# A graph network of two layers: an extra column from the SBUF table, SyncE's column in two halves

**Profile.** How to read it: one execution, slowest core, us unless ns; L and a number is a source line. 1 busy time by engine, 2 the same in 40 slices (tenths; PEclk the granted TensorE clock), 3 DMA queues, 4 the chain that set the end, 5 groups by cost and what they waited for, 6 DMA issues and landing times. The chain is left out here.

```text
span 3919.7 us, 98345 instructions
## 1 busy us (share of the span) xinstructions
PE 2464.9 (63%) x15223; PEld 2202.5 (56%) x15223; DVE 1822.5 (46%) x8268; ACT 1611.6 (41%) x8430; POOL 2867.7 (73%) x3023
## 2 busy tenths in 40 slices
PE   5777777767776777676744565555555555554555
PEld 5766666666766666666634454444444444443454
DVE  4445544554455445544543444444444434444443
ACT  2333333333333333333334455445545544554452
POOL 4777777777777777777747777777777777777774
PEclk8878778878777777788865556556555655655566
DMA  7444444444444444444422222222222222222221
GB/s 185 116 114 119 119 121 114 118 119 121 114 116 119 121 116 116 119 122 116 116 65 57 63 61 61 66 61 61 63 63 61 60 64 62 60 62 63 59 60 47
DMA packets 206298, 356.72 MB, mean 91 GB/s; under 512 B 76699, under 2 KB 84646, under 8 KB 205589
## 3 DMA queue, kind: packets, MB, share of 16 engines
q0 software_dynamic: 96320, 197.46, 19.9%
q10 hardware_dynamic: 58798, 104.82, 9.2%
q1 hardware_dynamic: 50470, 48.43, 4.1%
HBM read 324.84 MB, written 25.60 MB: 89 GB/s over the span
## 5 line engine op out<-in xcount | busy, mean ns | idle before, releaser
L585 POOL DMA_INDIRECT both_got<-table,both_idx x3010 | 2843.1, 945 | 996.1 <-issue 880.2
L761 PE MATMUL both_window<-both_hot,both_got 128*128 128x64 f32 x3128 | 667.2, 388 | 744.8 <-DVE sums L789 320.1
L761 PEld LDWEIGHTS both_window<-both_hot,both_got 128*128 128x128 f32 x3128 | 623.9, 297 | 811.1 <-DVE both_hot L772 473.8
L696 ACT COPY both_cols_t<-table_t 128x1 f32 x6144 | 653.3, 187 | 367.2 <-issue 363.1
L729 ACT ACTIVATE both_msg<-both_msg 128x512 f32<-128x512 f32 x391 | 246.2, 630 | 916.1 <-DVE both_msg L782 905.9
L761 PE MATMUL both_window<-both_hot,both_msg 128*128 128x64 f32 x3128 | 463.3, 298 | 247.6 <-issue 179.0
L782 DVE TENSOR_TENSOR both_msg<-both_ps_p,both_got 128x512 f32<-128x512 f32 x391 | 269.8, 690 | 725.4 <-DMA both_got<-table,both_idx 517.5
L761 PEld LDWEIGHTS both_window<-both_hot,both_msg 128*128 128x128 f32 x3128 | 443.3, 219 | 277.7 <-issue 203.1
L742 PE MATMUL both_ps_p<-wm,both_eaT 128*128 128x128 f32 x3128 | 505.7, 315 | 0.0
L696 DVE COPY both_cols_t<-table_t 128x1 f32 x3072 | 368.7, 154 | 235.4 <-issue 232.8
L742 PEld LDWEIGHTS both_ps_p<-wm,both_eaT 128*128 128x128 f32 x3128 | 473.8, 231 | 0.0
(11 more groups left out here) (135 smaller groups left out, 2174.3 us busy)
## 6 DMA issues: line engine op xcount, KB each, us to landing
both_ea<-in_edge_attr ACTq DMA_DIRECT2D x390, 256.0 KB
both_single<-table SPq DMA_DIRECT2D x5888, 0.5 KB
both_got<-table,both_idx POOLq DMA_INDIRECT x3010
xb<-in_x SPq DMA_DIRECT2D x24, 256.0 KB, 6.6
table<-tb SPq DMA_DIRECT2D x24, 256.0 KB, 3.6
both_xb<-in_x SPq DMA_DIRECT2D x24, 256.0 KB
x_dram<-both_x SPq DMA_DIRECT2D x24, 256.0 KB
table<-both_u SPq DMA_DIRECT2D x24, 256.0 KB
```

The source lines that it names most:

```text
L585: pool.indirect_dma_start(out=got[:, s, j, :], out_offset=None, in_=table, in_offset=bass.IndirectOffsetOnAxis(ap=idx[:, s, j:j + 1], axis ...
L696: copied = act.copy(to, row_of) if eng is act else dve.tensor_copy(to, row_of)
L761: last = pe.matmul(win_sum[k % 2], rows, hot[:, k % 4, j, :], start=(j == 0), stop=(j == J - 1))
```

**Old kernel.**

| | before |
|---|---|
| time, median of 3 runs (lowest to highest) | 3924.97 us (3924.61 to 3925.42) |
| time of the profiled execution | 3922.27 us |
| span of the profiled execution | 3919.7 us |
| GpSimd busy | 2867.7 us (73%) |
| TensorE busy | 2464.9 us (63%) |
| VectorE busy | 1822.5 us (46%) |
| ScalarE busy | 1611.6 us (41%) |
| mean granted clock of TensorE, share of full speed | 0.693 |

**Task.**

```python
edge_index = stack([src, dst])
x = layernorm(x + L0(x, edge_index, edge_attr_128))
x = layernorm(x + L1(x, edge_index))

def L0(x, ...):                       # D = 128
    msg = relu(concat([x[src], edge_attr]) @ W_msg + b_msg)
    mean = segment_sum(msg, dst) / maximum(counts, 1)
    h = concat([x, mean]) @ W_upd + b_upd
    return relu(layernorm(h) * gamma + beta + x)

def L1(x, ...):
    hW = gelu(layernorm(x) * g1 + b1) @ W_conv
    agg = segment_sum(hW[src] * dinv[src] * dinv[dst], dst)      # with self loops
    f = layernorm(x + agg + b_conv) * g2 + b2
    return x + gelu(gelu(f @ W1 + b1) @ W2 + b2)
```

**Modification.** In layer 1 four columns, not three, of each 16th group come from the table in SBUF, through two column buffers instead of three. SyncE's column now belongs to the group in the middle of each 16, and is handed over in two halves of 64 rows. The node numbers that registers are loaded from are put in SBUF once (those of SyncE's column early in layer 0, those of the four columns late in layer 0), and SyncE's loads of them during layer 1 are gone. ScalarE copies the sums of a node batch in place of VectorE, except for the last batch. The address of the window of sums is loaded into a register in another form.

```diff
-COLS = 3
-BUFS = 3
+COLS = 4
+BUFS = 2
 CHUNK = 8
 CHUNKS = P // CHUNK
 OWN_GROUPS = GROUPS // PACE
 SP_ROWS = P // PACE
 EARLY = 3
+SHIFT = PACE // 2
+HALF = P // 2
...
-        xs_sp = sb("xs_sp", [1, OWN_GROUPS, P], I32)
+        xs = sb("xs", [1 + COLS, OWN_GROUPS, P], I32)
...
-                xs = sb(L + "xs", [1, COLS, P], I32, ph)
                 cols_t = sb(L + "cols_t", [P, BUFS, P], F32, ph)
-                xs_in = [sem(f"xs_in{c}") for c in range(COLS)]
...
-                single_in, single_ok, single_put = [sem(f"single_in{r}") for r in range(4)], sem("single_ok"), sem("single_put")
+                half_in = [[sem(f"half_in{h}{r}") for r in range(2)] for h in range(2)]
+                half_put = [sem(f"half_put{h}") for h in range(2)]
                 numbers_in = sem("numbers_in")
 
             def has_single(k):
 
-                return by_sp and k % PACE == PACE - 1 and 1 <= k // PACE < OWN_GROUPS
+                return by_sp and k % PACE == PACE - 1 - SHIFT and k // PACE >= 1
+
+            def single_count(i, k):
+
+                return own_group(i, k)
...
-                return dve if n % COLS == COLS - 1 else act
+                return dve if n % 8 in (1, 4, 6) else act
...
+            def numbers(eng, rows, column, group):
+
+                at = src[0:OWN_GROUPS * PACE * GROUP].rearrange(
+                    "(a m g p j) -> g j a m p", a=1, g=PACE, p=P, j=J)[group, column]
+                with nc.allow_non_contiguous_dma("the indices of columns that Pool leaves out"):
+                    eng.dma_start(xs[rows:rows + 1], at).then_inc(numbers_in, 16)
+
             def load_numbers(i, k):
 
-                if layer == 0 and not is_loop(i) and k == 4:
-                    numbers = src[0:OWN_GROUPS * PACE * GROUP].rearrange(
-                        "(a m g p j) -> g j a m p", a=1, g=PACE, p=P, j=J)[PACE - 1]
-                    with nc.allow_non_contiguous_dma("the indices of single columns"):
-                        sp.dma_start(xs_sp[:], numbers[0]).then_inc(numbers_in, 16)
+                if layer == 0 and not is_loop(i) and k == (OWN_GROUPS - 1) * PACE + SHIFT:
+                    for c in range(COLS):
+                        numbers(sp, 1 + c, J - COLS + c, PACE - 1)
 
             def fetch_single(i, k):
 
-                if not is_loop(i) and not 1 <= k // PACE < OWN_GROUPS:
+                m, first = own_group(i, k + SHIFT), SP_ROWS * ((k + SHIFT) % PACE)
+                if not is_loop(i) and not 1 <= m < OWN_GROUPS:
                     return
-                m, first = own_group(i, k), SP_ROWS * (k % PACE)
-                if layer == 0 and not is_loop(i) and k == PACE:
+                if layer == 0 and not is_loop(i) and k + SHIFT == PACE:
+                    numbers(sp, 0, 0, PACE - 1 - SHIFT)
                     sp.wait_ge(numbers_in, 16)
-                at = xs_sp[0:1, bass.ds(m, 1), first:first + SP_ROWS].rearrange("a m r -> a (m r)")
+                at = xs[0:1, bass.ds(m, 1), first:first + SP_ROWS].rearrange("a m r -> a (m r)")
                 nodes = nc.values_load_multi_w_load_instructions(
                     at, engines=[sp.engine], min_val=0, max_val=N - 1,
                     skip_runtime_bounds_check_because="the indices are those of nodes")[1]
-                if first == 0 and (is_loop(i) or k >= 2 * PACE):
-                    sp.wait_ge(single_put, m - 1)
+                h = first // HALF
+                if first % HALF == 0 and (is_loop(i) or m >= 2):
+                    sp.wait_ge(half_put[h], m - 1)
                 for r, node in enumerate(nodes):
-                    sp.dma_start(single[first + r:first + r + 1, :], table[bass.ds(node, 1), :]).then_inc(single_in[r % 4], 16)
-                if k % PACE == PACE - 1:
-                    for r in range(4):
-                        sp.wait_ge(single_in[r], m * (16 * P // 4))
-                    sp.sem_inc(single_ok, 1)
-
-            def put_single(i, k):
+                    sp.dma_start(single[first + r:first + r + 1, :], table[bass.ds(node, 1), :]
+                                 ).then_inc(half_in[h][r % 2], 16)
+
+            def put_half(h, i, k):
 
                 if not has_single(k):
                     return
-                act.wait_ge(single_ok, own_group(i, k))
+                m, rows = single_count(i, k), slice(h * HALF, (h + 1) * HALF)
+                for r in range(2):
+                    act.wait_ge(half_in[h][r], m * (16 * HALF // 2))
                 after(act, turn_act, got_used, se.done(i, k - SLOTS))
-                act.copy(got[:, k % SLOTS, 0, :], single[:]).then_inc(single_put, 1)
-
-            def load_column(m, c):
-
-                first = (m * PACE + PACE - 1) * GROUP
-                at = src[bass.ds(first, GROUP)].rearrange("(a p j) -> j a p", a=1, j=J)[J - COLS + c]
-                with nc.allow_non_contiguous_dma("the indices of one column"):
-                    sp.dma_start(xs[:, c, :], at).then_inc(xs_in[c], 16)
-
-            def first_columns():
-                for c in range(COLS):
-                    load_column(0, c)
-
-            def next_column(i, k):
-
-                c = complete(k)
-                if c is None or not is_loop(i) and k // PACE >= OWN_GROUPS - 1:
-                    return
-                m = own_group(i, k)
-                sp.wait_ge(filled_act, m * COLS + (c + 1))
-                sp.wait_ge(filled_dve, m * COLS + (c + 1))
-                load_column(m + 1, c)
+                act.copy(got[rows, k % SLOTS, 0, :], single[rows, :]).then_inc(half_put[h], 1)
...
-                        after(eng, turn, xs_in[c], (m + 1) * 16)
                         if is_loop(i) or k // PACE * COLS + c >= BUFS:
                             after(eng, turn, col_t, m * COLS + (c + 1 - BUFS))
                     first = n % CHUNKS * CHUNK
+                    at = xs[1 + c:2 + c, bass.ds(m, 1), first:first + CHUNK].rearrange("a m r -> a (m r)")
                     nodes = nc.values_load_multi_w_load_instructions(
-                        xs[0:1, c, first:first + CHUNK], engines=[eng.engine], min_val=0, max_val=N - 1,
+                        at, engines=[eng.engine], min_val=0, max_val=N - 1,
                         skip_runtime_bounds_check_because="the indices are those of nodes")[1]
                     for r, node in enumerate(nodes):
                         to = cols_t[:, c % BUFS, first + r:first + r + 1]
...
-                first = dve.value_load(base_i[0:1, bass.ds(se.item(i, k), 1)], min_val=0, max_val=N)
+                first, = nc.values_load_multi_w_load_instructions(
+                    base_i[0:1, bass.ds(se.item(i, k), 1)], engines=[dve.engine], min_val=0, max_val=N,
+                    skip_runtime_bounds_check_because="the bases are those of nodes or N")[1]
...
-                    stages["sp"] = [(-2, next_column)]
...
-                stages["sp"] = stages["sp"] + [(0, load_numbers), (-EARLY, fetch_single)]
-                stages["act"] = [(-2, put_single)] + stages["act"]
-            return stages, gathers_end, flushed, counted, seg_ok, first_columns
+                stages["sp"] = stages["sp"] + [(-EARLY, fetch_single), (0, load_numbers)]
+                stages["act"] = [(-3, lambda i, k: put_half(0, i, k)),
+                                 (-1, lambda i, k: put_half(1, i, k))] + stages["act"]
...
+            def copy_sums(eng, i, k):
+                if eng is not copier(i, k):
+                    return
+                part = part_of(i, k)
+                summed(eng, turn_dve if eng is dve else turn_act, i, k, flushed)
+                st.reuse(eng, c["pa"], i, k, 1)
+                to, sums_of = aS[:, :, 0:part], nodes_of(sums, st.item(i, k), part)
+                (dve.tensor_copy(to, sums_of) if eng is dve else act.copy(to, sums_of)).then_inc(c["aS"], 1)
...
+                    "act": [(-3, copy_x), (0, copy_counts), (0, lambda i, k: copy_sums(act, i, k)), (3, lambda i, k: norm_root(0, i, k)),
...
+            def add_bias(i, k):
+                part = part_of(i, k)
                 dve.wait_ge(e["x_in"], st.done(i, k, 16))
...
+        def copier(i, k):
+
+            return dve if not is_loop(i) and k == BATCHES - 1 else act
...
-                        if own is not None:
-                            first_columns()
                         weights()
                         run_together(sp, stages["sp"], nodes["sp"])
                         ended()
+                        if layer == 0:
+                            sp.wait_ge(numbers_in, 16 * (1 + COLS))
```

More of the change, by code:

```diff
@@ L754, in segment @@
                     if has_single(k):
-                        pe.wait_ge(single_put, own_group(i, k))
+                        for h in range(2):
+                            pe.wait_ge(half_put[h], single_count(i, k))
                 se.reuse(pe, flushed, i, k, 2)
@@ L778, in add @@
                 if has_single(k):
-                    dve.wait_ge(single_put, own_group(i, k))
```

(65 more changed lines are left out.)

**Effect.** Faster: a run takes 0.98% less time than it did.

| | before | after |
|---|---|---|
| time, median (lowest to highest) of 4 runs each | 3924.95 us (3924.61 to 3925.42) | 3885.4 us (3882.35 to 3890.82) |
| ratio | | 0.9902, 95% interval 0.9888 to 0.9915 |
| time and span of the profiled execution | 3922.27 and 3919.7 us | 3883.74 and 3879.8 us |
| busy: GpSimd, TensorE, VectorE, ScalarE | 2867.7, 2464.9, 1822.5, 1611.6 us | 2843.3, 2515.2, 1955.7, 1829.7 us |
| mean granted clock of TensorE | 0.693 | 0.698 |

What follows compares the result with a forecast made beforehand. GpSimd's gathers were taken to bound the edge part of both layers. From 3,925 us, minus 30 for fewer gathers, minus 10 for waits, plus 2 for number loads gave 3,887 us, range 3,874 to 3,906.

Steps and rivals of the forecast that it cites:

- 24 gathers fewer, 30 us: Layer 1, GpSimd: one more column per 16th group from SBUF removes 24 gathers of 1.249 us pitch, saving 30 us.
- SyncE held layer 1 back, 10 us of the 12 lost: Layer 1: SyncE's 77.1 us cycle exceeds GpSimd's 75; relieving it wins back 10 of 12 us lost to waits.
- Why SyncE's queue was overfull: Layer 1: number loads, two transfers and one buffer's wait fill SyncE's cycle; preloaded numbers and halves bring it to 71 us.
- ScalarE takes the extra work in its waits: Layer 1: 10.3 us more column copies per cycle, plus the sums' copy, fit into ScalarE's 12.6 us wait for statistics.
- the strongest rival: Layer 1: ScalarE's waits stay, its cycle grows from 75 to 81 us, delaying GpSimd 140 us, near 4,065; slower 0.07.
- The number loads late in layer 0, +2 us: Near the end of layer 0: four loads of 3,072 scattered numbers may cost some 2 us.
- Layer 0 gains nothing: Layer 0: its gathers already run at pitch, so no gain there.

**Why the prediction held, and where its steps were off.**

The main cause: GpSimd issues one gather every 1.249 us and bounds both layers, and the change takes 24 gathers from it in layer 1, 30 of the 39.6 us gained. Of the rest, 10.5 us are waits that GpSimd had in layer 1 because SyncE's queue was overfull, and 1.5 us are gathers that got shorter, less up to 5 us that the moved loads of node numbers cost at the end of layer 0. The forecast was 3,887 us, the time is 3885.4 us. That it came within 2 us is in part luck, as two misses have opposite signs: the loads cost more than was forecast, and the start, the tail and the shorter gathers gave what no term held.

- **24 gathers fewer, 30 us.** Right. With SyncE's part of the change alone (node numbers loaded ahead, its column in the middle group and in two halves) the kernel took 3915.7 us; the fourth column, ScalarE's copy of the sums and the new address form together brought it to 3885.4, 30.3 us less. In the traces that is 33.1 us in layer 1, 30 of them the 24 gathers, less 2.5 us more between the layers. The other 3 us are gathers that got shorter: with VectorE copying the sums of the node batches, the eleven longest gathers of layer 1 (1.13 to 1.38 us, where the median is 0.944) each overlapped such a copy, and with ScalarE copying them none took more than 1.06 us. Neither ScalarE's copy nor the address form was tried by itself, and in layer 0 VectorE's copies had lengthened hardly any gather, so this cause is read from the traces only and not shown.
- **SyncE held layer 1 back, 10 us of the 12 lost.** Right, in kind and in size. The pitch of layer 1 went from 1.2573 to 1.2492 us, which is 12 us: 10.5 of waits and 1.5 of shorter gathers. With SyncE's part alone all of the 10.5 us of waits were gone, with no gather removed. Its layer 1 still shortened only from 1845.8 to 1836.9 us, 8.9 us, since its gathers took 1.5 us longer in sum, again beside VectorE's copies. The change's 1.5 us of shorter gathers no term of the prediction held.
- **Why SyncE's queue was overfull.** The prediction gave the relief together to the node numbers loaded ahead (preloaded) and to the handing over of SyncE's column in two halves. The preloading did it. From 2900 to 3700 us SyncE's queue waited 11.2 us in the kernel before (for its rows to land), nothing with the numbers loaded in layer 1 again, and 19.6 us (for ScalarE's copies) in the changed kernel. So its own cycle there is 73.7 less 1.8, some 71.9 us, where the prediction had 71. With the column handed over whole, layer 1 took 1804.1 us against 1803.8 with the halves. With the numbers loaded in layer 1 again (four loads per cycle, halves kept) SyncE's cycle was 76.5 us against GpSimd's 73.7, layer 1 took 1831.2 us and the kernel 3908.4. So without the preloading 27 of the 42 us that layer 1 gained would have been given back. One load cost SyncE 1.0 to 1.3 us of its queue, half of the 2.3 us that had been taken for it ahead of the experiment, which had put that kernel near 3,965 us.
- **Why a 77 us cycle cost only some 12 us.** SyncE's cycle (76.7 us on average late in layer 1) exceeded GpSimd's 74.9 by 1.8 us, 23 times, 41 us in all, and yet GpSimd lost 10.5 to it: a lead of some 30 us, an estimate from these two numbers, goes first. The windows of 400 us in the kernel before hold 320 gathers each from 2150, 2550 and 2950 us on, and 315 from 3350 us on. With the numbers loaded in layer 1 it comes earlier: 321 gathers in each 400 us until 2950 us, 310 after that.
- **ScalarE takes the extra work in its waits.** Right. Its column copies went from (607.4 + 340.8) us for 5,712 of them to (764.3 + 448.0) us for 7,167; per cycle of 256 and of 320 copies that is 42.5 and 54.1 us, 11.6 more where 10.3 was forecast. Its wait for VectorE's statistics fell from 289.2 to 4.3 us. Most of that was VectorE standing 249 us behind late loads of x, which SyncE's queue issues: with SyncE's part alone that wait was gone and ScalarE's was down to 81.3 us; the rest went with the other parts of the change. So the strongest rival, ScalarE's cycle growing to 81 us and a time of 4,065, did not happen: most of the wait was SyncE's lateness handed on, and the room was there.
- **The number loads late in layer 0, +2 us.** The step that was too small, and it had stood without a row. The gap between the layers grew from 36.7 to 41.4 us, 4.7 us. With the loads early in layer 0 it is 36.6 us and the kernel takes 3879.5 us, 5.9 less. The size differs from one execution to the next: with the column handed over whole and the same late loads, the profiled gap was 39.2 us and the median 3881.7. So the loads cost 2.6 to 4.8 us in the gap of the two traces. The prediction said nothing of where the cost would arise; it lay in the DMA engines. From 1900 to 1960 us SyncE's queue moved 12,384 packets, nearly all of them the 12,288 numbers of 4 bytes each. They took 41.3% of the 16 engines' time, and the gathers' packets took 46.5% in place of 20.5%. One add of VectorE waited 8.82 us for its gathered rows, TensorE and VectorE were behind when the last gather was issued, and at the end of the layer nothing hides that. The Trainium skill, "DMA: Bandwidth & Descriptors", section "Rules for kernel authors", says that a transfer whose last dimension is strided becomes one descriptor per element; the packet count agrees. Its section "Queues, rings and completion order" says that each DMA engine takes turns between its queues, draining a packet of several descriptors from one before it goes on to the next. The gathers' share more than doubling beside the small transfers fits that; the turns themselves show in no trace here.
- **Layer 0 gains nothing.** Right: 1923.1 and 1922.8 us from its first to its last gather.

Against the sum of the prediction, the trace has 0.5 us more gained from SyncE's relief, 1.5 us from shorter gathers that no term held, 2.7 us more lost between the layers, and 1.8 us at the tail and 0.8 in layer 0 and ahead of it gained that no term held either. Moving SyncE's column to the middle group was in every kernel that ran beside the one before, so what it does by itself is open.

**What to carry to other kernels.**

Work out the cycle of every helper queue, the issuing ones too, and compare it with the bounding engine's cycle; an excess of 2 us per cycle hides behind buffers for many cycles and then costs its full price, so look at the last third of a loop, and see what the next gain of the bounding engine would make of it. A long wait on another engine may be one queue's lateness handed on twice, and then it is room for more work once that queue is relieved. Scattered loads of single numbers belong early in a long loop (groups 12 to 30 of 391 here), where the loop has time to catch up, and not ahead of its end. And where the bounding engine is busy at a fixed length, look at its longest instructions and at what ran beside them.

**What the runs showed of the hardware that was not expected.**

- A SyncE transfer of 128 scattered numbers cost its queue only 1.0 to 1.3 us, but four transfers of 3,072 numbers issued together held the queue for 44.62 us and the DMA engines for about 60. Issued six groups apart early in layer 0, each of the four took 0.82 to 0.85 us of the queue.
- The length of GpSimd's gathers is nearly fixed (median 0.944 us, also while the DMA engines were full of small packets), and the long ones of layer 1, up to 1.38 us, overlap VectorE's 128x512 copy of the sums from SBUF to SBUF. With ScalarE making that copy, the longest was 1.06 us. In layer 0 the same overlap left the gathers at 1.00 us or less in the kernel before; what decides it is open.
- The kernels with late number loads spread more from run to run: 8.5 us over 4 runs (the change), 8.3 over 4 (whole column) and 5.6 over 10 (SyncE's part alone), against 0.8 over 5 and 2.0 over 4 without them. The kernel before spread by 0.8 us over 4 runs on one chip and by 5.0 over 14 on another occasion, so this stays an observation.
- ScalarE's copy of the sums of a batch took 1.09 us each (25.2 us for 23); VectorE had taken 0.62 us for the same copies in the kernel before (14.3 us for 23).
